# Attention and MLP layer on eight cores: the later heads' first stacks formed by TensorE instead of by transfers

## The chip, the cores and the metric

The kernel runs on all 8 cores of one Trainium2 chip, as one launch. The metric is the device time in microseconds of the slowest core. Two cores share one of the four batch elements and take turns by tiles of 512 rows; no core talks to another.

## The reference

Shapes: x is 4 x 2048 x 256 (f32), 16 heads of 16 columns, hidden width 1024.

```python
x = x + attn(layernorm(x))      # causal softmax attention, 16 heads, scale 1/4, output projection and bias
x = x + ffn(layernorm(x))       # bitlinear to 1024, plus gate * (x v^T fast_b^T u^T); relu; square; bitlinear to 256
# bitlinear(x, w): scale = mean |w| per row; w -> round(w / scale) clipped to -1..1, times scale; x @ w.T
```

## The kernel before

Each core owns two chunks of 512 query rows and sees four chunks of keys. It runs three stages, and each engine has its own instruction list in each: `build_qkv` (norm, projections), `build_attention`, `build_mlp`.

**Parts.** `build_qkv` evicts q and k transposed into `parts`: tile m of chunk n is 128 rows (64 rows for each row half r, ordered as 16 columns by 4 head pairs y) by 512 columns, once as a high part (0) and once as a low part (1). These `parts` lie in the memory that `probs`, the ring of exponentials, takes later, so exponentials wait until the parts are read.

**Stacks.** A score needs a stack: for each row half r, 48 rows that hold three slots of 16 (combinations of high and low parts, `Q_PART` and `K_PART`), then marks for the causal mask, then two rows for the row maximum. `Stacks` exist for the early heads (units 0, 1) and the later heads (units 2, 3). `load_stacks` (L688 and on, DMA issue at L701) fills one entry of `LOADS` with six transfers from SBUF to SBUF of 128 KB, all on SP's queue. `LOADS` has 12 entries: three for each of (first chunk, early), (first chunk, later), (second chunk, early), (second chunk, later). SP issues LOADS[3:6] (18 transfers, later heads, first chunk) after the first stage and before it goes through the plan; LOADS[8], LOADS[9] follow row store 0 and LOADS[10:12] follow row store 1 (`AFTER_ROWS`).

**Plan.** `plan()` writes out one order of events that all engines of the attention stage follow. An *item* (`form_max`, L1393) is a set of score matmuls into a slot of `ps_m` for the row maximum, reduced by VectorE (L1198, L1205, L1209); there are two slots. After the last item of a task, VectorE finds and splits the maximum, TensorE turns it (`turn_max`, L1377, event "rows"), ScalarE copies it (L1152), and SP stores it into the stack (`store_rows`, L1053). A *bank* is one score matmul set (`scores`, L1409) into one of the three banks of `ps_s`, taken by ScalarE's exponential (L1142). *Values* (L1436) multiply with v. `RING_USES` numbers the uses of the three banks of `ps_s`.

**The opening.** Before the first bank, the plan has 28 items (`OPENING`): items 0 to 9 belong to task 0 and 10 to 19 to task 1 (early heads), items 20 to 27 to task 2 (later heads, first chunk). Behind each item TensorE issues filling matmuls (`fill`, L347): two per item, six more ahead of a row turn, 16 behind item 27. Row turn 0 follows item 12, row turn 1 follows item 22. The first item of a task waits for its stacks (`stack_in`), item 20 also for the later heads' marks. The first bank waits for row store 0.

Of the kernel before, what the change touches and what calls it, by code (L numbers as in the profile page):

```python
# [6 lines left out]
F32R = mybir.dt.float32r  # L7
# [35 lines left out]
ROW = 64  # L43
Q_PART = [0, 1, 0]
K_PART = [0, 0, 1]
# [81 lines left out]
OPENING = MAX_END[1] + 8  # L127


SPOTS = 4  # L130
# [72 lines left out]


RING_USES = {event: i for i, event in enumerate(event for event in plan() if event[0] in ("bank", "rows"))}


# [65 lines left out]
class Lead:  # L273
# [17 lines left out]
    def take_rooms(self, nc, ctx, keep):  # L291
# [4 lines left out]
        with ExitStack() as prep:  # L296
            self.late = LateWeights(nc, prep, ctx)
        self.xn, x1 = t.sb("mxn", [P, TT, DIM], side=right), t.sb("x10", [P, TT, DIM], side=right)
        self.o_t = t.sb("o_t", [P, 2, KD, CH], F32R, side=right)
# [300 lines left out]
class Shared:  # L600

    def __init__(self, nc, ctx, sems):
        t = Tensors(nc, ctx, sems)
        with ExitStack() as room:
            self.x = [Tensors(nc, room, sems).sb(f"x{i}", [P, TT, DIM]) for i in (2, 3)]
        self.early = Stacks(t, [0, 1], "left")
        self.probs = t.sb("probs", [P, RING, GH, CH])
        self.vs = t.sb("vs", [P, KT, HEADS, VW])
# [8 lines left out]
        self.early_marks, self.late_marks = t.sem("early_marks"), t.sem("late_marks")  # L617
        self.stack_in = {stack: t.sem(f"stack_in{stack[0]}_{stack[1][0]}") for stack in sorted({stack_of(load) for load in LOADS})}
# [4 lines left out]
        flat_probs = self.probs[:].rearrange("p a b s -> p (a b s)")  # L623
        self.parts, at = [], 0
        for n in range(NKC):
            size = len(tiles_of(n)) * PARTS * CH
            self.parts.append(flat_probs[:, at:at + size].rearrange("p (m a s) -> p m a s", a=PARTS, s=CH).bitcast(F32R))
            at += size
# [18 lines left out]

AFTER_ROWS = {0: [LOADS[8], LOADS[9]], 1: LOADS[10:12]}

# [36 lines left out]


def load_stacks(sp, sh, load):  # L688

    what, c, units = load  # L690
    stacks = sh.stacks(units[0])
    n, m = (SHARERS * c, 0) if what == "q" else (c, KD)
    m += units[0] // 2
    tile = sh.parts[n][:, tiles_of(n).index(m)]
# [55 lines left out]
def build_qkv(nc, io, keep, scr, sh, sems):  # L750

    with ExitStack() as ctx:
# [5 lines left out]
        norm = Norm(t, "attn")  # L758
        w_qkv_in, w_o_in = t.sb("w_qkv_in", [P, KD, 3 * DIM], side="right"), t.sb("w_o_in", [P, KD, DIM], side="right")
        w_qkv_loaded, w_o_loaded = t.sem("w_qkv_in"), t.sem("w_o_in")  # L760
# [154 lines left out]
        def scalar(act):  # L915

            def set_values(first, end):

                return act.copy(vs[:, first:end].rearrange("p j h e -> p (j h) e"),
                                ones[:].rearrange("p (o e) -> p o e", o=1).to_broadcast([P, (end - first) * HEADS, VW]))  # L920

            act.wait_ge(ones_set, 1)
            set_values(0, KT // 2)
# [23 lines left out]
            def body(n, used, u, left):  # L947
# [72 lines left out]
def build_attention(nc, io, keep, scr, sh, lead, sems):  # L1020

    with ExitStack() as ctx:
# [18 lines left out]
        def sync(sp):  # L1041
# [82 lines left out]
        def scalar(act):  # L1124
# [4 lines left out]
            def exponentials(s, bank):  # L1129

                if bank == 0:
# [3 lines left out]
                    if s in (0, 3):  # L1135
                        for units in ((0, 1), (2, 3)):

                            act.wait_ge(stack_in[s // 3, units], 16 * STACK)
# [28 lines left out]
            for what, x in PLAN:  # L1167
                if what == "bank":
                    exponentials(*x)
                elif what == "rows":  # L1170
                    take_rows(x)
# [183 lines left out]
        def tensor(pe):  # L1355
# [8 lines left out]
            def await_bank(use):  # L1364
# [4 lines left out]
                return use % BANKS  # L1369

            def turn_max(k):

# [6 lines left out]
            def form_max(y):  # L1379
# [442 lines left out]
```

## Time and profile before

| | us |
|---|---|
| median of 3 runs | 380.49 |
| the three runs | 379.78, 380.49, 403.85 |
| the profiled execution | 376.63 |
| span of its slowest core (core 3) | 374.9 |
| spans of the eight cores | 363.9 to 374.9 |
| TensorE busy / VectorE / ScalarE / GpSimd | 335.5 / 286.5 / 216.1 / 60.3 |

The rows further down come from the profiled execution. Times are microseconds from the start of the core's span unless they are marked ns; PE is TensorE, PEld its weight loads, DVE is VectorE, ACT is ScalarE, SP issues transfers, L701 is line 701 of the kernel before. The clock is given as a share of 2.4 GHz: 1.00 is the upper level, 0.50 the lower (1.2 GHz), and values between are a mix over the stretch. Ends of matmuls are modelled, so the start of the next one tells more than the end of the last.

### The profile page before, as it was taken

The numbers are of one execution on the slowest core, as the hardware profiler recorded it, in microseconds if no ns is written. First come the engines' busy times: TensorE is split into PE (matmuls) and PEld (weight loads), VectorE is DVE, ScalarE is ACT, GpSimd is POOL, SyncE is SP. The second block draws the span as 40 slices with busy tenths as digits, with TensorE's granted clock in tenths as the row PEclk, the third lists the DMA queues.
The fourth block names the chain that finished last, engine by engine and source line by source line (L and its number), as shares of the span: only waits on it lengthen the run. The fifth ranks groups of instructions, "written<-read, shape, count | busy, mean of one in ns | idle before, by whom it ended". The sixth has DMA issues, their size and how long they took to land.

```text
span 374.9 us, 7102 instructions; the slowest of 8 cores (363.9 to 374.9 us)
## 1 busy us (share of the span) xinstructions
PE 335.5 (90%) x2761; PEld 196.7 (52%) x2761; DVE 286.5 (76%) x628; ACT 216.1 (58%) x396; POOL 60.3 (16%) x72
## 2 busy tenths in 40 slices
PE   7598989931999999999999999999999997959995
PEld 2487864520555544454345444444444455839884
DVE  4869849950667799999999999999497835465742
ACT  6663320000025688888888888888875755552570
POOL 5000000000001011210001001000146110272290
PEclk9799999985795799999999999999999999898999
DMA  7869999987292000010000000400174000130101
GB/s 176 194 89 122 135 136 137 104 138 139 53 136 37 1 32 3 31 32 4 30 3 3 31 1 4 123 32 3 23 195 153 0 2 3 49 93 3 56 0 58
DMA packets 19846, 24.00 MB, mean 64 GB/s; under 512 B 6216, under 2 KB 12200, under 8 KB 19652
## 3 DMA queue, kind: packets, MB, share of 16 engines
q1 hardware_dynamic: 19812, 23.54, 33.6%
q8 instruction: 22, 0.36, 0.4%
q14 instruction: 12, 0.10, 0.1%
HBM read 10.57 MB, written 3.33 MB: 37 GB/s over the span
## 4 chain that ended last, share of the span: by engine, by line
PE 62%; DVE 13%; DMA 12%; SPq 6%; ACT 3%; issue 2%; POOLq 1%; POOL 0%; DVEq 0%; ACTq 0%
PE ps_acc L1436 19%; PE ps_s L1409 15%; PE ps_m L1393 9%; DMA ks<-probs 6%; SPq L701 4%; PE ps_acc L347 3%; DMA r_in<-r_scr 2%; DMA w_qkv_in<-in_L_attn_W_attn 2%; PE ps_acc L1692 2%; DVE sums_masked L1205 2%; DVE maxes L1198 2%; DVE xn_t L580 1%; DVE probs L889 1%; PE ps_s L1692 1%; PE ps_m L1468 1%
## 5 line engine op out<-in xcount | busy, mean ns | idle before, releaser
L1142 ACT ACTIVATE probs<-ps_s 128x512 f32<-128x512 f32 x288 | 155.5, 596 | 52.2 <-PE ps_s L1409 48.6
L1198 DVE TENSOR_REDUCE maxes<-ps_m 128x2 f32<-128x1024 f32 x80 | 96.7, 1220 | 19.4 <-PE ps_m L1393 18.8
L1436 PE MATMUL ps_acc<-probs,vs 128*32 128x256 f32 (+1 forms) x1280 | 93.7, 376 | 2.3 <-ACT acc_sb L1165 1.9
L1393 PE MATMUL ps_m<-ks,qs 56*128 56x512 f32 (+3 forms) x416 | 67.7, 369 | 17.1 <-DMA ks<-probs 14.2
L1205 DVE CUSTOM_DVE_ANT_0 sums_masked<-ps_m,window 128x512 f32<-128x512 f32 (+1 forms) x128 | 73.2, 620 | 10.4 <-PE ps_m L1393 8.9
L1409 PE MATMUL ps_s<-qs,ks 58*128 58x512 f32 (+3 forms) x384 | 77.5, 422 | 0.0
L1409 PEld LDWEIGHTS ps_s<-qs,ks 58*128 58x128 f32 x384 | 36.5, 190 | 54.5 <-ACT probs L1142 47.6
L1113 POOL TENSOR_SCALAR_AFFINE_SELECT probs<-probs 128x512 f32<-128x512 f32 x32 | 20.9, 665 | 266.0 <-ACT probs L1142 266.0
L1393 PEld LDWEIGHTS ps_m<-ks,qs 56*128 56x128 f32 x416 | 38.7, 195 | 32.2 <-issue 18.4
L1436 PEld LDWEIGHTS ps_acc<-probs,vs 128*32 128x32 f32 x1280 | 27.0, 109 | 38.8 <-issue 24.5
L1152 ACT CAST max_rows<-ps_s 32x128 fp32r<-32x128 f32 x8 | 2.0, 247 | 50.0 <-PE ps_s L1377 49.9
L1595 POOL TENSOR_TENSOR hid<-square,hid 128x512 fp32r<-128x512 f32 x16 | 24.0, 1522 | 28.1 <-DVE square L1606 24.1
L347 PE MATMUL ps_acc<-w_o 128*128 128x512 f32 x82 | 28.2, 454 | 0.0
L1606 DVE TENSOR_TENSOR square<-relu 128x512 f32<-128x512 f32 x12 | 13.1, 1095 | 7.0 <-ACT relu L1665 6.5
L347 PEld LDWEIGHTS ps_acc<-w_o 128*128 128x128 f32 x82 | 14.2, 202 | 6.8 <-issue 3.5
L227 PE MATMUL ps_qk<-xn_t,w_qkv 128*128 128x512 f32 x24 | 10.9, 453 | 4.8 <-DVE xn_t L580 4.8
L1665 ACT ACTIVATE relu<-ps_s 128x512 f32<-128x512 f32 x16 | 9.5, 596 | 8.2 <-PE ps_s L229 6.7
L228 PE MATMUL ps_s<-mxn_t,w 128*128 128x512 f32 x32 | 12.6, 395 | 0.0
L227 PE MATMUL ps_s<-mxn_t,w 128*128 128x512 f32 x32 | 12.6, 395 | 0.0
L229 PE MATMUL ps_s<-mxn_t,w 128*128 128x512 f32 x32 | 12.6, 395 | 0.0
L951 ACT ACTIVATE probs<-ps_qk,b_qk 128x512 fp32r<-128x512 f32 x12 | 8.0, 684 | 8.0 <-PE ps_qk L229 8.0
L889 DVE SCALAR_TENSOR_TENSOR probs<-ps_qk,b_qk,probs 128x512 fp32r<-128x512 f32 x12 | 8.4, 746 | 4.3 <-ACT probs L951 4.3
(144 smaller groups left out, 393.1 us busy)
## 6 DMA issues: line engine op xcount, KB each, us to landing
ks<-probs SPq DMA_DIRECT2D x48, 128.0 KB, 13.4
qs<-probs SPq DMA_DIRECT2D x24, 128.0 KB, 10.4
x<-in_x SPq DMA_DIRECT2D x4, 512.0 KB, 8.1
o_scr<-acc_sb SPq DMA_DIRECT2D x8, 256.0 KB, 2.3
ks<-k_marks_scr SPq DMA_DIRECT2D x4, 320.0 KB
latent<-in_L_ffn_w_fc SPq DMA_DIRECT2D x1, 1024.0 KB, 6.3
mx<-in_x SPq DMA_DIRECT2D x2, 512.0 KB, 8.2
o_in<-o_scr SPq DMA_DIRECT2D x4, 256.0 KB
```

The source lines that it names most:

```text
L227: pe.matmul(out, sh, mh, start=start, stop=False)
L347: pe.matmul(bank, w_o[:, 0, 0, 0:P], w_o[:, 0].rearrange("p k d -> p (k d)"), start=True, stop=True, skip_group_check=True)
L701: sp.dma_start(dst.bitcast(F32), tile[r * P // 2:(r + 1) * P // 2, part].bitcast(F32)).then_inc(sh.stack_in[stack_of(load)], 16)
L1113: pool.affine_select(out=tile, in_=tile, compare_op=ALU.is_ge, fill=0.0, base=0, pattern=[[0, GH], [1, P]], channel_multiplier=-1).then_in ...
L1142: act.activation(probs[:, s % RING, bank], ps_s[:, use % BANKS], ACT.Exp).then_inc(ring_taken, 1)
L1198: last = dve.tensor_reduce(most[:, :, p, t, spot], ps_m[:, 2 * slot:2 * slot + 2], AX.X, ALU.max)
L1205: last = dve.tensor_tensor_reduce(sums_masked[:, use % SLOTS, r, 0:width], ps_m[:, 2 * slot + r, 0:width], window[:, windowed(t):windowed( ...
L1393: last = pe.matmul(ps_m[:, 2 * slot + r, col:col + width], stacks.q[c][rows, stacks.at(u, p), tt * P:(tt + 1) * P], stacks.k[rows, stacks. ...
L1409: last = pe.matmul(ps_s[:, place, col:col + width], stacks.k[rows, stacks.at(u, p), j * P:(j + 1) * P], stacks.q[c][rows, stacks.at(u, p), ...
L1436: last = pe.matmul(ps_acc[h * VW:(h + 1) * VW, q0 + a - col:q0 + b - col], vs[:, j, GH * u + h], probs[:, s % RING, h, a:b], start=(s in T ...
L1595: pool.tensor_tensor(hid[:, 1, m], square[:, m], hid[:, 0, m].bitcast(F32), ALU.subtract).then_inc(low_done, 1)
L1606: dve.tensor_tensor(square[:, m], relu[:, m], relu[:, m], ALU.mult).then_inc(dve_squared, 1)
```

## The change

The stacks of LOADS[3:6] are no longer filled by transfers. A selection matrix of zeros and ones (`turner`) is built by ScalarE in the first stage, after chunk 0, in the place of the raw qkv weights. In the attention stage, behind each of items 0 to 11, TensorE multiplies a part with the matrix (two matmuls, high and low part, into one bank of `ps_s`), so that the 48 rows of each half stand in the stack's order; ScalarE copies both halves into the stack. Items 0 to 11 have one filling matmul instead of two. Item 20 waits for the last of these copies (`ring_taken`) instead of a transfer's semaphore. `LOADS[8:12]` (24 transfers, second chunk) are issued where LOADS[3:6] were, ahead of the whole plan, and `AFTER_ROWS` is gone. `Q_PART` has another order of the same terms. The first bank of the ring that exponentials take still waits for the early stacks.

```diff
-Q_PART = [0, 1, 0]
+Q_PART = [1, 0, 0]
+TURNS = (1 + SHARERS) * GH
-    got = [event for y in range(by[0]) for event in max_events(y)]
+    got = [event for y in range(by[0]) for event in max_events(y) + [("turn", y)] * (y < TURNS)]
-RING_USES = {... if event[0] in ("bank", "rows"))}
+RING_USES = {... if event[0] in ("bank", "rows", "turn"))}
-AFTER_ROWS = {0: [LOADS[8], LOADS[9]], 1: LOADS[10:12]}
+TURNED = [(load, y) for load in LOADS[3:6] for y in range(GH)]
+TURNER_GROUPS, TURNER_ONES = 19, [((1, 3), 0), ((5, 7), 1), ((11, 12), 0), ((15, 16), 1)]
+TURN_FROM = {("q", 0): 0, ("q", 1): 11, ("k", 0): 1, ("k", 1): 9}
+def turner_of(sh, what, part, y):
+    first = TURN_FROM[what, part]
+    return sh.turner[:, first:first + 2 * GH].rearrange("p g (d y) -> p y (g d)", y=GH)[:, y]
 # build_qkv, ScalarE
+            def build_turner():
+                act.wait_ge(weights_split, 1)
+                halves = [keep["ident"][:, r * ROW:(r + 1) * ROW].rearrange("p (o s) -> p o s", o=1) for r in range(2)]
+                act.activation(sh.turner[:, 0:TURNER_GROUPS], halves[0].to_broadcast([P, TURNER_GROUPS, ROW]), ACT.Copy,
+                               scale=0.0).then_inc(sh.turner_set, 1)
+                act.wait_ge(sh.turner_set, 1)
+                for (first, end), r in TURNER_ONES:
+                    last = act.copy(sh.turner[:, first:end], halves[r].to_broadcast([P, end - first, ROW]))
+                last.then_inc(sh.turner_set, 1)
                 if left >= 2:
                     norm.take_root(act, n + 2)
+                if n == 0:
+                    build_turner()
 # build_attention, SP
-            for load in LOADS[3:6]:
+            for load in LOADS[8:12]:
                 load_stacks(sp, sh, load)
                 if what == "rows":
                     store_rows(x)
-                    for load in AFTER_ROWS.get(x, []):
-                        load_stacks(sp, sh, load)
 # build_attention, ScalarE
+            def take_turned(i):
+                (what, c, units), y = TURNED[i]
+                use = RING_USES["turn", i]
+                act.wait_ge(ring_filled, use + 1)
+                for r in range(2):
+                    rows = slice(ROW * r, ROW * r + TERMS)
+                    dst = sh.later.q[c][rows, y] if what == "q" else sh.later.k[rows, y, c * CH:(c + 1) * CH]
+                    last = act.copy(dst, ps_s[rows, use % BANKS])
+                last.then_inc(ring_taken, 1)
 # build_attention, TensorE
+            def turn_part(i):
+                load, y = TURNED[i]
+                n, m = source_of(load)
+                bank = await_bank(RING_USES["turn", i])
+                if i == 0:
+                    pe.wait_ge(sh.turner_set, 2)
+                for part in range(PARTS):
+                    last = pe.matmul(ps_s[:, bank], turner_of(sh, load[0], part, y), sh.parts[n][:, tiles_of(n).index(m), part],
+                                     start=(part == 0), stop=(part == PARTS - 1), skip_group_check=True)
+                last.then_inc(ring_filled, 1)
-                    pe.wait_ge(stack_in[stack_for(u, c)], 16 * STACK)
+                    if stack_for(u, c) in stack_in:
+                        pe.wait_ge(stack_in[stack_for(u, c)], 16 * STACK)
+                    else:
+                        pe.wait_ge(ring_taken, RING_USES["turn", TURNS - 1] + 1)
-                        fill(pe, keep["w_o"], ps_acc[:], ITEM_FILLS if x + 1 < OPENING else LAST_FILLS)
+                        fill(pe, keep["w_o"], ps_acc[:], 1 if x < TURNS else ITEM_FILLS if x + 1 < OPENING else LAST_FILLS)
+                elif what == "turn":
+                    turn_part(x)
```

## Rows read from the trace of the kernel before

**Rows 1.** Spans and mean granted TensorE clock, by core
```profile
core 3: 374.9 us, clock 0.941
...
core 5: 363.9 us, clock 0.948
...
core 7: 374.6 us, clock 0.936
```

**Rows 2.** Chain that ended last, core 3: start us, us, what
```profile
70.67 22.01 DMA ks<-probs
```

**Rows 3.** TensorE's timeline, core 3: start, us, line, out<-in, count [idle before <-releaser]
```profile
53.88 0.50 PE L1393 MATMUL ps_m<-ks,qs 56*128 56x512 f32 x2 [1.32 <-DMA qs<-q_marks_scr]
...
54.98 0.50 PE L1393 MATMUL ps_m<-ks,qs 56*128 56x512 f32 x2
...
65.56 0.50 PE L1393 MATMUL ps_m<-ks,qs 56*128 56x512 f32 x2
...
70.57 0.50 PE L1393 MATMUL ps_m<-ks,qs 56*128 56x384 f32 x4
...
92.77 0.79 PE L1393 MATMUL ps_m<-ks,qs 56*128 56x512 f32 x2 [14.15 <-DMA ks<-probs]
...
100.16 0.50 PE L1393 MATMUL ps_m<-ks,qs 56*128 56x384 f32 x4
...
105.09 3.93 PE L347 MATMUL ps_acc<-w_o 128*128 128x512 f32 x16
108.95 0.51 PE L1409 MATMUL ps_s<-qs,ks 58*128 58x512 f32 x2
```

**Rows 4.** Stretches, core 3: length, engines' busy us, then clock, DMA share, GB/s
```profile
53.88:67.98 14.10, 13.74 (x64) 6.69 (x64) 13.45 (x38) 0.00 (x0) 0.00 (x0) 1.00 1.03 132
...
108.95:128.00 19.05, 18.06 (x138) 9.82 (x137) 14.09 (x42) 11.01 (x21) 1.94 (x4) 0.64 0.34 41
```

**Rows 5.** SP's timeline, core 3: transfers issued, with the time of issuing
```profile
53.54 3.81 SPq L701 DMA_DIRECT2D qs<-probs  x6
57.39 14.47 SPq L701 DMA_DIRECT2D ks<-probs  x12
71.91 2.50 SPq L1053 DMA_DIRECT2D qs<-max_rows  x2
```

**Rows 6.** Stretches again: two of core 3, then one of core 7
```profile
92.00:98.00 6.00, 5.23 (x14) 2.77 (x15) 3.62 (x11) 0.00 (x0) 0.00 (x0) 0.50 0.48 120
98.00:101.50 3.50, 3.50 (x19) 2.30 (x19) 1.46 (x7) 0.25 (x1) 0.00 (x0) 0.87 0.00 0
...
100.30:104.00 3.70, 3.70 (x19) 2.16 (x18) 1.24 (x5) 0.26 (x1) 0.00 (x0) 0.74 0.00 1
```

**Rows 7.** ScalarE's timeline, core 3, first stage
```profile
16.78 3.59 ACT L919 COPY vs<-ones 128x4096 f32<-128x4096 f32 x1
...
27.79 0.20 ACT L500 ACTIVATE root_attn<-var_attn 128x4 f32<-128x4 f32 x1 [2.98 <-DVE var_attn L471]
...
31.25 1.08 ACT L572 CAST xn_t<-ps_t 128x512 fp32r<-128x512 f32 x2 [0.91 <-PE ps_t L979]
```

**Rows 8.** VectorE's timeline, core 3, first stage
```profile
33.65 1.28 DVE L580 TENSOR_TENSOR xn_t<-ps_t,xn_t 128x512 fp32r<-128x512 f32 x2
```

**Rows 9.** TensorE's timeline, item 20 and first score of core 7, then core 5
```profile
93.82 0.79 PE L1393 MATMUL ps_m<-ks,qs 56*128 56x512 f32 x2 [14.63 <-issue]
...
111.00 0.51 PE L1409 MATMUL ps_s<-qs,ks 58*128 58x512 f32 x2
...
83.45 0.79 PE L1393 MATMUL ps_m<-ks,qs 56*128 56x512 f32 x2 [6.61 <-issue]
...
100.48 0.51 PE L1409 MATMUL ps_s<-qs,ks 58*128 58x512 f32 x2
```

**Rows 10.** TensorE's timeline, core 3: eight value matmuls in the slow stretch and behind it
```profile
118.50 1.08 PE L1436 MATMUL ps_acc<-probs,vs 128*32 128x256 f32 x8
...
128.81 0.64 PE L1436 MATMUL ps_acc<-probs,vs 128*32 128x256 f32 x8
```

More of the change, by code:

```diff
@@ L202, in plan @@
     return got
-RING_USES = {event: i for i, event in enumerate(event for event in plan() if event[0] in ("bank", "rows"))}
+RING_USES = {event: i for i, event in enumerate(event for event in plan() if event[0] in ("bank", "rows", "turn"))}
 def banks_taken(s):
@@ L297, in take_rooms @@
             self.late = LateWeights(nc, prep, ctx)
+        t.sb("behind_turner", [P, KD * 3 * DIM], side=right)
         self.xn, x1 = t.sb("mxn", [P, TT, DIM], side=right), t.sb("x10", [P, TT, DIM], side=right)
@@ L606, in __init__ @@
         self.early = Stacks(t, [0, 1], "left")
+        with ExitStack() as room:
+            self.w_qkv_in = Tensors(nc, room, sems).sb("w_qkv_in", [P, KD, 3 * DIM], side="right")
+        self.turner = t.sb("turner", [P, KD * 3 * DIM // ROW, ROW], F32R, side="right")
+        self.turner_set = t.sem("turner_set")
+        with ExitStack() as room:
+            all_parts = Tensors(nc, room, sems).sb("parts", [P, RING * GH * CH], F32R)
         self.probs = t.sb("probs", [P, RING, GH, CH])
@@ L617, in __init__ @@
         self.early_marks, self.late_marks = t.sem("early_marks"), t.sem("late_marks")
-        self.stack_in = {stack: t.sem(f"stack_in{stack[0]}_{stack[1][0]}") for stack in sorted({stack_of(load) for load in LOADS})}
+        self.stack_in = {stack: t.sem(f"stack_in{stack[0]}_{stack[1][0]}") for stack in sorted({stack_of(load) for load in LOADS if load not in LOADS[3:6]})}
         self.l_done, self.v_copied = t.sem("l_done"), t.sem("v_copied")
@@ L621, in __init__ @@
         self.masked, self.window_set = t.sem("masked"), t.sem("window_set")
-        flat_probs = self.probs[:].rearrange("p a b s -> p (a b s)")
         self.parts, at = [], 0
@@ L626, in __init__ @@
             size = len(tiles_of(n)) * PARTS * CH
-            self.parts.append(flat_probs[:, at:at + size].rearrange("p (m a s) -> p m a s", a=PARTS, s=CH).bitcast(F32R))
+            self.parts.append(all_parts[:, at:at + size].rearrange("p (m a s) -> p m a s", a=PARTS, s=CH))
             at += size
@@ L685, with source_of @@
 STACK = (1 + SHARERS) * len(PLACES)
+def source_of(load):
+    what, c, units = load
+    n, m = (SHARERS * c, 0) if what == "q" else (c, KD)
+    return n, m + units[0] // 2
+def turner_of(sh, what, part, y):
+    first = TURN_FROM[what, part]
+    return sh.turner[:, first:first + 2 * GH].rearrange("p g (d y) -> p y (g d)", y=GH)[:, y]
 def load_stacks(sp, sh, load):
@@ L691, in load_stacks @@
     stacks = sh.stacks(units[0])
-    n, m = (SHARERS * c, 0) if what == "q" else (c, KD)
-    m += units[0] // 2
+    n, m = source_of(load)
     tile = sh.parts[n][:, tiles_of(n).index(m)]
@@ L758, in build_qkv @@
         norm = Norm(t, "attn")
-        w_qkv_in, w_o_in = t.sb("w_qkv_in", [P, KD, 3 * DIM], side="right"), t.sb("w_o_in", [P, KD, DIM], side="right")
+        w_qkv_in, w_o_in = sh.w_qkv_in, t.sb("w_o_in", [P, KD, DIM], side="right")
         w_qkv_loaded, w_o_loaded = t.sem("w_qkv_in"), t.sem("w_o_in")
@@ L1136, in exponentials @@
                         for units in ((0, 1), (2, 3)):
-                            act.wait_ge(stack_in[s // 3, units], 16 * STACK)
+                            if (s // 3, units) in stack_in:
+                                act.wait_ge(stack_in[s // 3, units], 16 * STACK)
                 use = RING_USES["bank", (s, bank)]
@@ L1169, in scalar @@
                     exponentials(*x)
+                elif what == "turn":
+                    take_turned(x)
                 elif what == "rows":
@@ L1369, in await_bank @@
                 return use % BANKS
+            def turn_part(i):
+                load, y = TURNED[i]
+                n, m = source_of(load)
+                bank = await_bank(RING_USES["turn", i])
[5 more added lines that the diff above has]
+                last.then_inc(ring_filled, 1)
             def turn_max(k):
@@ L1507, in tensor @@
                     if x < OPENING:
-                        fill(pe, keep["w_o"], ps_acc[:], ITEM_FILLS if x + 1 < OPENING else LAST_FILLS)
+                        fill(pe, keep["w_o"], ps_acc[:], 1 if x < TURNS else ITEM_FILLS if x + 1 < OPENING else LAST_FILLS)
+                elif what == "turn":
+                    turn_part(x)
                 elif what == "rows":
```

## Prediction

> **What bounds the kernel now.** I read the spans of the eight cores first. Core 3 is the slowest with 374.9 us, core 7 is close to it and core 5 is 11 us ahead [rows 1]. So something that differs from core to core sets the end. The chain that ended last on core 3 holds one long transfer piece, 22.01 us of `ks<-probs` up to 92.68 us [rows 2]. The PE timeline shows the place: TensorE works through the opening's items from 53.88 us, has nothing after about 78.6 us, and starts item 20 (the first of the later heads) at 92.77 us after 14.15 us idle, released by that transfer [rows 3]. On core 7 the same gap is 14.63 us, on core 5 it is 6.61 us [rows 9].
>
> Is this wait on the path to the end, or is it taken up later? From the first score matmul to the end core 3 needs 374.9 - 108.95 = 265.95 us, core 7 374.6 - 111.00 = 263.6 us, core 5 363.9 - 100.48 = 263.4 us [rows 1, 3, 9]. Core 5 reaches its first score 8 to 10 us earlier and ends that much earlier, so what the opening gains arrives at the end.
>
> **Removed: the wait.** Item 20 no longer waits for stack loads but for the last turn's copies. The last turn follows item 11, and eight items lie between. Gain 14.15 us on core 3. Item 20 still waits for the later heads' marks. Their transfers are issued right before the first of the 18 loads, at 53.54 us [rows 5]; even with the 22.01 us that the slowest stack load took from issue to landing [rows 2] they are in by 75.6 us, ahead of item 20 (about 80.7 us after the change). I take no wait there.
>
> **Removed: the slow clock behind the wait.** Items 20 to 22 with row turn 1 take 100.16 - 92.77 = 7.39 us. The same pieces of work, items 10 to 12 with row turn 0, take 70.57 - 65.56 = 5.01 us at the full clock [rows 3]. TensorE stood idle before, and its clock was at the lower level (1.2 GHz). Without the idle stretch the difference, 2.38 us, goes too. Floor 0 (the clock falls anyway), ceiling 2.4.
>
> **Added on TensorE: twelve turns.** Items 0 to 11 lose one filling matmul each and gain two of 128x512, so one more each. Sixteen fills take 108.95 - 105.09 = 3.86 us, 0.24 us each [rows 3]. A plain item with two fills takes TensorE 54.98 - 53.88 = 1.10 us [rows 3]; the mean of the twelve is 14.10 / 12 = 1.175 us [rows 4], because VectorE holds it up at some (13.45 of 14.10 us busy) and two of twelve have more matmuls. With 0.24 more, TensorE needs 1.34 us at ten items and about 1.45 at two, 16.3 us together, and VectorE's hold-ups disappear below that. Cost 16.3 - 14.1 = 2.2 us. Floor: 1.0 us, if half of it fills pauses. The turner's columns are read four elements apart, which no weight load of before shows. If such a load cost a second matmul's time each (0.24 more for 24 matmuls), 5.8 us would come on top: ceiling 8 us. I take the price of the fills, whose weights are as large, since weight loads run beside matmuls in every row.
>
> **Added on ScalarE: 24 copies of 48x512 from PSUM.** The nearest row casts two tiles of 128x512 from PSUM in 1.08 us [rows 7], so a turn costs ScalarE about 1.1 us, 13 us in all, in a stretch where it stands idle, beside TensorE's 1.34 us per item and with three banks between. Hidden; were it 1.4 us a turn it would pace the twelve, 16.8 us, 0.5 us more than above.
>
> **Added on ScalarE in the first stage: the turner.** One activation over 19 x 64 = 1216 columns: 3.59 us for 4096 columns [rows 7] gives 1.1 us; four small copies of 64 to 128 columns, 0.3 us each as an estimate from the same row with its start; about 2.4 us. It stands behind the root at 27.79 us, ending 30.4. The two evictions behind it, before the split copies at 31.25 us, move back and the split copies start near 31.7. Who waits is VectorE's subtraction at 33.65 us, which needs ScalarE's copy [rows 8]; ready at 32.8. Hidden with 0.9 us left. Without that cover it would cost up to 2.4 us.
>
> **Moved: 24 stack loads ahead of row store 0.** Before, SP issued 18 loads (later heads, first chunk), then row store 0 at 71.91 us, then 12 loads, then row store 1 and 12 more. Now the 18 are gone and the 24 of the second chunk stand ahead of row store 0. The first score matmul needs row store 0. The 18 issues took 3.81 + 14.47 us, the last 12 of them at 1.2 us each [rows 5]: the queue is full. 24 at that pace end at 57.4 + 18 x 1.2 = 79 us, so row store 0 goes out at about 79 us, not at 72, and its data lie behind all 24. When would they land? Core 3's transfers die out at 98.0 us with 30 loads issued since 53.54; in 92 to 98 us 120 GB/s flow although only 0.48 of the engines are busy, and nothing after [rows 6]. A load is 128 KB; at the 132 GB/s of the first twelve items [rows 4] it is 0.99 us. Six loads fewer: 98.0 - 5.9 = 92.1 us. Core 7 has its queue empty at about 100.3 [rows 6], so 94.4 us. Hidden on core 3 by 2 us (its first score is at 94.6 us, below), on core 7 barely. Floor: no wait; ceiling: it lands when the 30 loads did, 98.0 (core 3) and 100.3 (core 7), a wait of 3.4 and 5.1 us.
>
> The Trainium skill (DMA: Bandwidth & Descriptors, Queues, rings and completion order, and the section on the semaphore's 16) says that each engine takes its descriptors in ring order, and that a transfer is complete only when the slowest of its engines has finished. By it the half of the engines that lags decides, as the 0.48 share agrees, and row store 0 lands at the very end of the 24 loads, which is the late row store among the rivals.
>
> **The sum.** First score of core 3: 108.95 - 14.15 - 2.38 + 2.2 = 94.6 us. Span: 374.9 - 14.3 = 360.6 us. Core 7: items 20 to 22 follow 93.82 with the slow clock too (allowed 3 us); 374.6 - 14.6 - 3.0 + 2.2 = 359.2. Core 5: about 363.9 - 6.6 - 2.4 + 2.2 = 357.1. The cores move together, core 3 stays last. Around its span the profiled execution has 376.63 - 374.9 = 1.7 us: 362.3 us. The median of before's runs is 380.49, 3.9 above the profiled execution. If that offset is longer waits for these loads, it goes with them; if not, it stays: 362.3 to 366.2. I take 365, nearer the upper end, since no row shows where the offset lies.
>
> **Rivals.**
> - *The forecast*, wait gone and nothing in its place: 362 to 367 us. Chance 0.60.
> - *Row store 0 comes late.* For it: it now stands behind six more loads than before, and the queue was full. Against it: in all six loads fewer were issued by then than by 98 us. Wait of 2 to 6 us at the first score: 367 to 371 us. Chance 0.12.
> - *A second slow-clock stretch goes as well.* From 108.95 to 128 us the mean clock is 0.64 [rows 4], and eight value matmuls take 1.08 us where they take 0.64 a little later [rows 10]. The lower level holds for (1 - 0.64) / 0.5 x 19.05 = 13.7 us, which would shrink to 8.1; VectorE and ScalarE give back some of it, so 4 us: 361 us and down to 359. For it: it might be an echo of the idle stretch. Against it: core 5 idles half as long, and the scores start there as everywhere with VectorE drained and TensorE in gaps. Chance 0.13.
> - *The turn becomes the opening's bound* (strided weights or slow copies): 3 to 6 us more, 368 to 371. Chance 0.05.
> - *No gain that can be told.* Stack traffic holds up the opening as before: row store 0 lands after 94.6 + 7 = 101.6 us on core 3, which needs the transfers from 53.5 us on, 5.1 MB at 132 GB/s for 38.6 us, to run at 106 GB/s. About 375 us. Chance 0.07.
> - *Slower.* The same mechanism with its turning point at 94.6 + 14.3 = 108.9 us: landing later than that loses. For 2% it must land at 116.5 us, 37 us after its issue, where the slowest load of before needed 22.01 [rows 2]. 388 us. Chance 0.03.
>
> **How the numbers follow.** A measurement of this kernel tells about 2% from no change, so 372.9 us is the border. Faster by over 2%: 0.60 + 0.12 + 0.13 + 0.05 = 0.90, less a little for sums of two of them, 0.89. Within 2%: 0.08. Slower: 0.03. The range takes the second slow stretch at its low end, 359, and late rows or dear turns at the high end, 371.
>
> **What would show it.** In the changed profile: no gap in TensorE's timeline before the first item of task 2 (right) or one ended by marks (wrong); the first score at about 94.6 us on core 3 (90 to 95 elsewhere), and no wait before it on the rows' transfer; items 0 to 11 at 1.34 us; copies at 0.55 us; the turner over by 30.5 us with VectorE's subtraction where it was; a slow-clock stretch still following the first scores; 264 to 266 us from the first score to the end. If the first score is late and TensorE idles between the last fills and it, the moved loads were mispriced. If the tail grows, the opening's gain is given back later.

## The result, and the profile after

| | before | after |
|---|---|---|
| median, us | 380.13 | 363.53 |
| the runs | 379.58, 379.78, 380.49, 403.85 | 362.28, 363.45, 363.62, 365.01 |
| ratio of after to before | | 0.957 [0.952, 0.962] |
| profiled execution / its longest span | 376.63 / 374.9 | 362.28 / 360.6 |
| spans of the eight cores | 363.9 to 374.9 | 354.5 to 360.6 |
| moved by transfers | 24.00 MB | 21.64 MB |

The run of 403.85 us is a disturbed one, and the ratios and intervals, here and below, leave such runs out. The forecast was 365 (359 to 371): the median lies 1.5 us below it, and the change is faster by more than 2%.

Spans by core, after. In the profiled execution core 2 is the slowest, not core 3 [rows 1]:

```profile
core 0: 354.5 us, clock 0.976
...
core 2: 360.6 us, clock 0.957
core 3: 357.1 us, clock 0.967
```

The shares of the chain that ended last, as the page of the profile gives them. Before, they were PE 62%, DMA 12% and SP's queue 6%:

```profile
PE 71%; DVE 16%; DMA 5%; ACT 4%; issue 2%; SPq 1%; POOLq 1%; POOL 0%; DVEq 0%; ACTq 0%
```

TensorE's timeline on core 2, the slowest (columns as in rows 3):

```profile
53.64 0.49 PE L1460 MATMUL ps_m<-ks,qs 56*128 56x512 f32 x2
54.06 0.50 PE L350 MATMUL ps_acc<-w_o 128*128 128x512 f32 x1
54.40 0.64 PE L1430 MATMUL ps_s<-parts,turner 128*128 128x512 f32 x2
54.97 0.50 PE L1460 MATMUL ps_m<-ks,qs 56*128 56x512 f32 x2
...
69.87 0.51 PE L1460 MATMUL ps_m<-ks,qs 56*128 56x256 f32 x4
...
79.77 0.73 PE L350 MATMUL ps_acc<-w_o 128*128 128x512 f32 x2
80.45 0.51 PE L1460 MATMUL ps_m<-ks,qs 56*128 56x512 f32 x2
...
85.47 0.50 PE L1460 MATMUL ps_m<-ks,qs 56*128 56x384 f32 x4
...
90.38 3.92 PE L350 MATMUL ps_acc<-w_o 128*128 128x512 f32 x16
94.23 0.51 PE L1476 MATMUL ps_s<-qs,ks 58*128 58x512 f32 x2
...
96.38 0.50 PE L1460 MATMUL ps_m<-ks,qs 56*128 56x512 f32 x2 [0.41 <-DVE maxes L1255]
...
97.67 0.50 PE L1460 MATMUL ps_m<-ks,qs 56*128 56x512 f32 x2 [0.56 <-DVE maxes L1259]
```

Item 20 (80.45 us) follows its fills with nothing in brackets: the gap of 14.15 us [rows 3] is gone. Items 20 to 22 with the row turn take 85.47 - 80.45 = 5.02 us where they took 7.39. Twelve items with a turn each take 69.87 - 53.64 = 16.23 us, 1.35 each, where they took 14.10 [rows 4]. The first score stands 40.6 us behind item 0, and so it does on all eight cores; on core 3 of before it was 108.95 - 53.88 = 55.1 us. Item 0 itself starts as before, at 51.2 to 53.9 us against 51.2 to 54.5: the turner costs the first stage nothing that shows. Core 3, after:

```profile
52.77 0.50 PE L1460 MATMUL ps_m<-ks,qs 56*128 56x512 f32 x2 [0.72 <-DMA qs<-q_marks_scr]
...
93.36 0.51 PE L1476 MATMUL ps_s<-qs,ks 58*128 58x512 f32 x2
```

Stretches of core 2 after (columns as in rows 4): the twelve items, then what follows the first score.

```profile
53.64:69.87 16.23, 16.23 (x78) 10.99 (x78) 15.05 (x41) 12.77 (x22) 0.00 (x0) 1.00 1.02 131
...
94.23:118.00 23.77, 22.57 (x160) 11.95 (x163) 17.54 (x53) 12.68 (x25) 2.49 (x4) 0.58 0.01 2
...
96.00:104.00 8.00, 6.83 (x43) 3.86 (x47) 7.00 (x24) 5.27 (x11) 0.64 (x1) 0.63 0.02 4
104.00:112.00 8.00, 8.00 (x56) 3.67 (x50) 5.12 (x14) 3.48 (x7) 1.22 (x2) 0.50 0.00 0
```

and the same stretch length behind the first score of core 0, which ends 6.1 us earlier:

```profile
92.37:116.14 23.77, 21.76 (x203) 11.39 (x206) 20.52 (x56) 16.42 (x33) 3.14 (x5) 0.86 0.01 3
```

The second slow-clock stretch, the one behind the first scores, is still there. The share of a stretch at the lower level is (1 - clock) / 0.5. In 23.77 us core 2 spends (1 - 0.58) / 0.5 x 23.77 = 20.0 us at the lower level, core 0 only 6.7 us, and gets through 160 matmuls where core 0 gets through 203. From first score to end core 2 needs 360.6 - 94.23 = 266.4 us and core 0 354.5 - 92.37 = 262.1. That is most of what now separates the cores. In the worst of it (104 to 112 us, clock 0.50) TensorE is busy all the time: at the lower level it is itself the bound, and VectorE and ScalarE are partly idle.

SP's timeline, core 3 (columns as in rows 5):

```profile
53.05 3.72 SPq L724 DMA_DIRECT2D ks<-parts  x6
56.81 6.59 SPq L724 DMA_DIRECT2D qs<-parts  x6
63.45 12.45 SPq L724 DMA_DIRECT2D ks<-parts  x12
75.94 1.42 SPq L1090 DMA_DIRECT2D qs<-max_rows  x2
```

ScalarE and VectorE of core 2, the first stage and one turn's copies; these answer to rows 7 and 8:

```profile
28.94 0.20 ACT L503 ACTIVATE root_attn<-var_attn 128x4 f32<-128x4 f32 x1 [3.22 <-DVE var_attn L474]
29.05 1.20 ACT L949 ACTIVATE turner<-ident 128x1216 fp32r<-128x1216 f32 x1
30.29 0.79 ACT L954 CAST turner<-ident 128x128 fp32r<-128x128 f32 x4
...
55.07 1.17 ACT L1189 CAST qs<-ps_s 48x512 fp32r<-48x512 f32 x2 [3.85 <-PE ps_s L1430]
```

```profile
34.81 1.27 DVE L583 TENSOR_TENSOR xn_t<-ps_t,xn_t 128x512 fp32r<-128x512 f32 x2
```

### The profile page after: what moved, and what is told of

Same layout as the page of the kernel before. It is cut to its first block, busy times and chain, and to the rows that moved or that the text cites. A ratio compares the mean times of both kernels' runs of the same rounds, so it can differ in the third digit from the quotient of the medians.

```text
span 360.6 us, 7140 instructions; the slowest of 8 cores (354.5 to 360.6 us)
## 1 busy us (share of the span) xinstructions
PE 335.2 (93%) x2773; PEld 198.8 (55%) x2773; DVE 288.0 (80%) x628; ACT 231.8 (64%) x425; POOL 62.9 (17%) x72
## 2 busy tenths in 40 slices
DMA packets 18406, 21.64 MB, mean 60 GB/s; under 512 B 5928, under 2 KB 11912, under 8 KB 18212
## 4 chain that ended last, share of the span: by engine, by line
PE 71%; DVE 16%; DMA 5%; ACT 4%; issue 2%; SPq 1%; POOLq 1%; POOL 0%; DVEq 0%; ACTq 0%
PE ps_acc L1503 22%; PE ps_s L1476 17%; PE ps_m L1460 12%; PE ps_acc L350 5%; DVE sums_masked L1255 2%; PE ps_acc L1761 2%; DVE parts L912 2%; DMA r_in<-r_scr 2%; DMA x<-in_x 2%; PE ps_s L1430 2%; DVE stats_attn L465 1%; DVE xn_t L583 1%; PE ps_s L1761 1%; PE ps_m L1535 1%; PE ps_m L1532 1%
## 5 line engine op out<-in xcount | busy, mean ns | idle before, releaser
L1503 PE MATMUL ps_acc<-probs,vs 128*32 128x256 f32 (+1 forms) x1280 | 94.9, 381 | 2.3 <-ACT acc_sb L1213 1.9
L1476 PE MATMUL ps_s<-qs,ks 58*128 58x512 f32 (+3 forms) x384 | 78.4, 426 | 0.0
L1460 PEld LDWEIGHTS ps_m<-ks,qs 56*128 56x128 f32 x416 | 39.2, 198 | 13.7 <-issue 5.1
L350 PE MATMUL ps_acc<-w_o 128*128 128x512 f32 x70 | 23.7, 436 | 0.0
L1675 DVE TENSOR_TENSOR square<-relu 128x512 f32<-128x512 f32 x12 | 13.2, 1096 | 5.9 <-ACT relu L1734 5.4
L350 PEld LDWEIGHTS ps_acc<-w_o 128*128 128x128 f32 x70 | 11.9, 187 | 6.2 <-issue 2.9
L986 ACT ACTIVATE parts<-ps_qk,b_qk 128x512 fp32r<-128x512 f32 x12 | 7.8, 681 | 6.5 <-PE ps_qk L231 6.5
L912 DVE SCALAR_TENSOR_TENSOR parts<-ps_qk,b_qk,parts 128x512 fp32r<-128x512 f32 x12 | 8.3, 745 | 4.0 <-ACT parts L986 4.0
L1200 ACT CAST max_rows<-ps_s 32x128 fp32r<-32x128 f32 x8 | 2.0, 247 | 14.5 <-PE ps_s L1440 14.5
```

The source lines that it names most:

```text
L350: pe.matmul(bank, w_o[:, 0, 0, 0:P], w_o[:, 0].rearrange("p k d -> p (k d)"), start=True, stop=True, skip_group_check=True)
L912: dve.scalar_tensor_tensor(parts[n][:, i, 1], ps_qk[:, m], keep["b_qk"][:, m:m + 1], parts[n][:, i, 0].bitcast(F32), ALU.add, ALU.subtract ...
L1460: last = pe.matmul(ps_m[:, 2 * slot + r, col:col + width], stacks.q[c][rows, stacks.at(u, p), tt * P:(tt + 1) * P], stacks.k[rows, stacks. ...
L1476: last = pe.matmul(ps_s[:, place, col:col + width], stacks.k[rows, stacks.at(u, p), j * P:(j + 1) * P], stacks.q[c][rows, stacks.at(u, p), ...
L1503: last = pe.matmul(ps_acc[h * VW:(h + 1) * VW, q0 + a - col:q0 + b - col], vs[:, j, GH * u + h], probs[:, s % RING, h, a:b], start=(s in T ...
L1675: dve.tensor_tensor(square[:, m], relu[:, m], relu[:, m], ALU.mult).then_inc(dve_squared, 1)
```

## The experiments

One theory and three rivals stand for the 16.6 us and what is left. **Theory A:** the wait before item 20 and the slow clock right behind it are gone, the turns cost 2.2 us of matmuls, and the rest of the change costs nothing. **Rivals:** the gain is partly the reordered transfers (B); a turn costs something else than its two matmuls less one fill (C); the second slow-clock stretch is an echo of the idle one (D). Each kernel below is after's with one edit unless said; ratios are to the kernel before on the same chip, and times on different chips are compared by them.

### The changed kernel again

> The changed kernel again, as the base for the three kernels beside it. Both theories: first scores at 92 to 95 us, spans 354 to 362 us by core, about 363.5 us, 0.957 of the kernel before.

Measured: 363.84 us, ratio 0.959 [0.953, 0.965]. Again the clock is at the lower level behind the first scores, here on core 1:

```profile
104.00:112.00 8.00, 8.00 (x58) 3.77 (x56) 4.49 (x11) 4.22 (x8) 1.22 (x2) 0.50 0.00 0
```

### Putting the wait back

```diff
                         pe.wait_ge(ring_taken, RING_USES["turn", TURNS - 1] + 1)
+                        pe.wait_ge(stack_in[1, (2, 3)], 16 * STACK)
```

> Item 20 also waits until all 24 stack loads have landed, which nothing in the changed kernel needs there. Theory (the gain is the removed wait plus the slow clock behind it, and it arrives at the end whole): the loads land at 86 to 88 us, TensorE stands 5 to 7 us before item 20 (80.5 us), its clock falls, items 20 to 22 take 7 us and not 5, and the end is 7 to 9 us later, 371 to 373 us. Rival 1 (the loads land FIFO late, as I forecast at first, 92 us): 11 us idle, end 13 us later. Rival 2 (the tail takes some of it up): end under 5 us later.

Measured: 376.76 us, ratio 0.995 [0.989, 1.001], from three of ten runs; all ten lie between 373.71 and 381.22, median 379.92. With the turns in place but the wait back, the gain is gone or nearly so. The wait names the last 18 of the 24 loads. TensorE's timeline, core 3, in the slowest of the ten:

```profile
95.59 0.79 PE L1461 MATMUL ps_m<-ks,qs 56*128 56x512 f32 x2 [14.52 <-DMA ks<-parts]
...
112.38 0.51 PE L1477 MATMUL ps_s<-qs,ks 58*128 58x512 f32 x2
```

In the next kernel, on the same chip, core 3's first score comes at 94.74 us; item 0 starts within 0.12 us of the same time in both. So the wait of 14.52 us costs 17.5 us at the first score; the other 3 are the slow clock behind it (0.79 instead of 0.50 in the first row), forecast as 2.4. Nothing of it comes back later: from the first score to the end core 3 needs 379.1 - 112.38 = 266.7 us here and 358.0 - 94.74 = 263.3 us in the next kernel. The loads landed later than this expectation had them (86 to 88 us), so the waits, 10.7 to 14.5 us on the eight cores, and the price came out longer; in the fastest run the loss is some 10 us, near the 7 to 9 expected. That the loss equals the gain is chance, since this wait is for other and more loads than before; what the run shows is the price of a wait at this place.

### The moved transfers alone

```diff
-            for load in LOADS[8:12]:
-                load_stacks(sp, sh, load)
                 if what == "rows":
                     store_rows(x)
+                    for load in AFTER_ROWS.get(x, []):
+                        load_stacks(sp, sh, load)
```

> The turns stay, but the 24 stack loads of the second chunk are issued behind row stores 0 and 1, as in the kernel before. Theory (the moved loads are hidden where they now stand, and would be hidden at the old place too): first score at the same place, 40.6 us behind item 0, the transfers now run at about 73 to 80 us and 86 to 98 us, end within 1 us of 363.8 us. Rival 1 (loads in the path of the rows cost something in the changed kernel): end 2 us or more earlier. Rival 2 (the exponentials of step 3 wait for loads that land about 98 to 100 us): a wait of ScalarE at about 104 us, end later.

Measured: 363.51, ratio 0.961 [0.956, 0.966]; after's interval covers it. TensorE's timeline of core 3:

```profile
54.11 0.49 PE L1462 MATMUL ps_m<-ks,qs 56*128 56x512 f32 x2
...
94.74 0.51 PE L1478 MATMUL ps_s<-qs,ks 58*128 58x512 f32 x2
```

The first score stands 40.6 us behind item 0 as in the changed kernel. Moving the 24 loads ahead of row store 0 neither gains nor costs. Rival B is out for the changed kernel.

The other side of it is the kernel before, with all 42 loads ahead of the plan and no turns:

```diff
-            for load in LOADS[3:6]:
+            for load in LOADS[3:6] + LOADS[8:12]:
                 load_stacks(sp, sh, load)
-                    for load in AFTER_ROWS.get(x, []):
-                        load_stacks(sp, sh, load)
```

> The kernel before with one part of the change alone: all 42 stack loads ahead of the plan, no turns. Theory (row store 0 lies behind them, and the first score waits for it): the queue of transfers runs empty at 53.5 us plus 42 loads, 104 to 109 us on the slower cores; the first score needs it at 109, so it starts 0 to 3 us later than before, end 0 to 3 us later, 380 to 383 us. Rival (each engine of the queue lags by its own amount, and the row store lands with the lagging half): the first score waits until all is empty, end 5 us or more later. Second rival: the 12 loads no longer run beside the first scores and nothing waits, end the same to 0.5 us.

Measured: 380.85 us (383.35 over all ten runs), ratio 1.006 [1.001, 1.011], 2.4 us slower: under 2%, though the interval leaves out 1. Its timeline, core 3, then a stretch of it:

```profile
104.36 3.93 PE L347 MATMUL ps_acc<-w_o 128*128 128x512 f32 x16
108.21 0.51 PE L1407 MATMUL ps_s<-qs,ks 58*128 58x512 f32 x2
```

```profile
108.21:140.00 31.79, 30.33 (x223) 15.07 (x224) 22.99 (x60) 18.27 (x36) 3.12 (x5) 0.62 0.01 3
```

Though row store 0 now stood behind 42 loads there is no wait in front of the first score. Of the change's two parts, the moved loads alone lose a little and the turns bring the gain. The loss lies behind the first scores and goes with the clock: core 3 spends (1 - 0.62) / 0.5 x 31.79 = 24.2 us at the lower level there, where before spent 13.7, and needs 270.1 us from the first score to the end instead of 265.95. Cores 6 and 7 do the same (24 us, 269.8 and 270.1 us). Why the stretch lasts longer was not isolated.

### What is next if the first score comes earlier

```diff
-..., ITEM_FILLS, LAST_FILLS = 18, 8, 2, 16
+..., ITEM_FILLS, LAST_FILLS = 18, 8, 2, 2
```

> Item 27 is followed by 2 filling matmuls and not 16. Theory (row store 0 has landed by 88 us, when the transfers die out, so the 16 fills cover nothing any more): first score 14 x 0.24 = 3.4 us earlier, at 90.8 us, end 3 us earlier, 360.5 us. Rival 1 (row store 0 lands only then): TensorE waits for it before the first score, gain under 1 us. Rival 2 (VectorE is behind and the items after the first score pay): gain 0 to 1.5 us.

Measured: 366.02, ratio 0.964 [0.957, 0.970], from two of four runs: not faster than the changed kernel (0.959), though the first score came 3.2 us earlier behind item 0 on five cores. Core 0 shows a wait that is hidden in the changed kernel:

```profile
91.19 0.50 PE L1476 MATMUL ps_s<-qs,ks 58*128 58x512 f32 x2 [1.27 <-DMA qs<-max_rows]
```

Cores 1 and 3 wait 0.35 and 0.31 us in the same way. So on three cores row store 0 was 2 to 3 us from costing something: the forecast's rival of the late row store lies just behind. And what the opening gained was given back: the slow-clock stretch began some 2 to 5 us earlier on seven cores and took 16.6 us on the average of the cores instead of 14.1. From the first score to the end the cores need 265.4 to 268.9 us, core 1 even 272.5 (263.4 to 267.6 in the changed kernel on this chip).

### What a turn costs, and what its filling matmul does

Four matmuls a turn instead of two:

```diff
+                for _ in range(2):
                     for part in range(PARTS):
                         last = pe.matmul(...)
```

> The changed kernel with each turn's two matmuls issued twice. Theory (a turn matmul costs 0.22 to 0.24 us of TensorE, and items 0 to 11 are paced by TensorE): items 0 to 11 take 1.80 us each, the first score is 24 x 0.23 = 5.4 us later, the end too, 369 us. Rival (the columns read four apart cost more than a fill): over 0.3 us a matmul, 7 us or more.

Measured: 369.64, ratio 0.973 [0.967, 0.979]. Timeline of core 2:

```profile
52.17 0.50 PE L1461 MATMUL ps_m<-ks,qs 56*128 56x512 f32 x2
...
52.95 1.09 PE L1431 MATMUL ps_s<-parts,turner 128*128 128x512 f32 x4
...
98.41 0.51 PE L1477 MATMUL ps_s<-qs,ks 58*128 58x512 f32 x2
```

The first score stands 98.41 - 52.17 = 46.24 us behind item 0, 5.6 more than after: 5.6 / 24 = 0.235 us a matmul, the price of a fill (0.24, [rows 3]). Weights whose columns stand four elements apart cost nothing extra on this path, although the weight loads themselves are longer: 310 ns each (309 in the changed kernel), where those of the fills take 187. They run beside the matmuls. The end moved with it, from a ratio of 0.957 and 0.959 to 0.973, which is 5 to 6 us. Two cores, 5 and 7, lost another 1.4 and 2.8 us: their clock stood at the lower level at the opening's start, core 7's so:

```profile
56.00:62.00 6.00, 6.00 (x16) 3.57 (x16) 2.54 (x5) 1.36 (x3) 0.00 (x0) 0.50 1.05 134
```

No filling matmul in items 0 to 11:

```diff
-fill(..., 1 if x < TURNS else ITEM_FILLS if x + 1 < OPENING else LAST_FILLS)
+fill(..., 0 if x < TURNS else ITEM_FILLS if x + 1 < OPENING else LAST_FILLS)
```

> Items 0 to 11 have no filling matmul beside their turn. Theory (TensorE paces the twelve items at 1.35 us since the change, each matmul of 128x512 costs 0.24 us of it): the twelve take 14.1 to 14.4 us and not 16.2, held by VectorE as before the change; first score and end 2 us earlier, 361.5 us. Rival 1 (ScalarE's copies, 1.17 us a turn, are the pace): the twelve take 14.0 us plus pauses, the same to the eye, but TensorE then waits for ScalarE. Rival 2 (the fills keep the clock up): the clock falls inside the opening and the end is 0 to 6 us later.

Measured: 363.40, 369.00, 369.25 and 371.81 us, so no ratio with an interval. In each of the last three one core is 4.7 us or more behind all the others, at a mean clock of 0.926 to 0.935. In the execution of 369.25 us, core 6, where the clock held:

```profile
51.76 0.49 PE L1460 MATMUL ps_m<-ks,qs 56*128 56x512 f32 x2
...
66.61 0.50 PE L1460 MATMUL ps_m<-ks,qs 56*128 56x256 f32 x4
```

Twelve items take 14.85 us instead of 16.23, and not the 14.1 to 14.4 forecast. A turn's two matmuls now hold TensorE for 0.80 us (core 6, from 52.18 to 52.98 us) where they took 0.57 (core 2 of after, 54.40 to 54.97). A likely reason, which no run isolates, is that the fill had stood beside the turner's longer weight loads. On cores 1, 5 and 7 the first score comes 1.2 to 1.4 us sooner behind item 0; on core 6 only 0.7, since TensorE waits 0.62 us there for row store 0, and cores 0, 2 and 3 wait 1.99, 1.19 and 0.33 us. Core 0, whose item 0 starts at 55.83 us:

```profile
97.10 0.72 PE L1476 MATMUL ps_s<-qs,ks 58*128 58x512 f32 x2 [1.99 <-DMA qs<-max_rows]
```

That is 41.3 us behind item 0, later than the 40.6 of the changed kernel: the late row store is not far off. Core 4 of the same execution, windows:

```profile
68.00:76.00 8.00, 8.00 (x27) 4.39 (x26) 5.51 (x17) 4.72 (x9) 0.00 (x0) 0.50 1.02 107
```

Here the clock stood at the lower level from 57 to 81 us, through most of the opening. The first score came 48.1 us behind item 0 and the core took 367.5 us. TensorE had idled 1.86 us ahead of item 0, for the marks. The fall alone is not the missing fill's doing: with one fill an item it comes too, behind idles of 1.20 us (core 3 of the first kernel with start fills, below) and 3.07 us (core 7 of the one above), but there the clock was back after 3 to 7 us and not after 24. So the single fill that the turns left in each item looks like cheap cover, from few cores. Of rival C, extra matmuls in a turn cost what fills cost, but a turn without its fill gives back less than a fill's time.

### The second slow-clock stretch

Three fills behind each of the first four pairs of banks:

```diff
                 if what == "bank":
                     scores(*x)
+                    if x[0] < 2 and x[1] % 2 == 1:
+                        fill(pe, keep["w_o"], ps_acc[:], 3)
```

> Three filling matmuls behind each of the first four pairs of banks, 12 in all, 2.9 us of matmul, of which the gaps there (0.4, 0.55, 0.4 us) hide some 1.4 us. Theory (the slow-clock stretch behind the first scores comes from TensorE's gaps there): the clock stays at the upper level from 96 to 112 us, cores come together at 354 to 356 us of span, end 2.5 to 5 us earlier, 359 to 361 us. Rival (the clock falls there whatever fills the gaps): clock stretch as before, end 1.5 us later, 365 us.

> The changed kernel with 12 filling matmuls behind the first banks once more, as the base for the two beside it: 358.5 to 360 us, 0.944 of the kernel before, no stretch at the lower clock behind 60 us.

Measured: 358.61 and 358.87, ratios 0.944 [0.939, 0.949] and 0.944 [0.940, 0.949]; against the changed kernel on the same chip the first is 5.2 us less. The windows of core 3 in the first:

```profile
96.00:104.00 8.00, 8.00 (x45) 4.49 (x45) 5.29 (x16) 4.44 (x9) 0.63 (x1) 1.00 0.01 2
104.00:112.00 8.00, 7.67 (x92) 4.33 (x90) 8.00 (x27) 6.63 (x13) 1.22 (x2) 1.00 0.01 2
```

Compare with core 2 of after above: 92 matmuls instead of 56 in the same 8 us, VectorE busy throughout. Behind the first scores the clock stays at the upper level on all eight cores up to 132 us, and in the first execution they need 260.0 to 261.9 us from the first score to the end, where core 0 of after needed 262.1 with 6.7 us at the lower level and core 2 266.4 with 20.0. Twelve matmuls, 12 x 0.24 = 2.9 us of work, save 5 us at the end. Other places still fall: this core stood at the lower level from 57 to 60 us, and in the second execution two cores had 3 to 4 us at the lower level near 260 us, which its expectation ruled out; every kernel here has such stretches between 310 and 347 us too, before included.

The same fills in the kernel before, where the idle stretch remains:

> The kernel before with the twelve filling matmuls behind the first banks. Theory (that slow-clock stretch comes from the gaps at the first scores alone and has nothing to do with the idle stretch ahead): it goes here too, end 4 to 5 us earlier, 375 us, though TensorE still idles 7 to 14 us before item 20. Rival (it is an echo of the idle stretch or needs a long warm run ahead): the clock falls at 113 us as before, end the same or 1.5 us later.

Measured: 374.70 us (375.11 over all four runs), ratio 0.990 [0.984, 0.996], 3.9 us less: under 2%, though the interval leaves out 1. Core 3, timeline and then windows:

```profile
92.36 0.80 PE L1393 MATMUL ps_m<-ks,qs 56*128 56x512 f32 x2 [15.05 <-DMA ks<-probs]
```

```profile
112.00:120.00 8.00, 8.00 (x66) 4.36 (x69) 7.93 (x28) 5.74 (x12) 1.13 (x2) 1.00 0.46 56
120.00:128.00 8.00, 7.66 (x103) 4.24 (x104) 7.97 (x22) 6.27 (x13) 1.36 (x3) 1.00 0.01 2
```

TensorE idles for 15.05 us and the clock is still at the upper level from 112 us on. With after's stretch, which comes without an idle one and is no shorter (13.2 us at the lower level on the average of the cores, 12.3 before), this settles rival D: the second stretch is no echo. It starts where the first scores put gaps of 0.41 and 0.56 us between TensorE's pieces, and filling those places removes it, in both kernels.

### With the clock held, fewer fills ahead of the scores

Two versions: the start fills with `LAST_FILLS` of 4, and the same with the loads behind the row stores (the edit of the moved transfers alone).

> Start fills as in that kernel, and 4 filling matmuls behind item 27 instead of 16. Theory (with the start fills the clock no longer needs the sixteen; what ends the opening next is row store 0 behind the 24 loads, about 91 to 94 us): first score 12 x 0.24 = 2.9 us earlier on cores with quick transfers, held by the row store on the others, gain 0.5 to 2.5 us against the start fills alone, with a wait on the rows' transfer of 0.5 to 2 us on the slowest core. Rival (the sixteen keep the clock up): a stretch at 0.50 comes back and the end is 3 us later.

> As the one before, and the 24 loads stand behind row stores 0 and 1 again. Theory (the loads ahead of row store 0 cost nothing under sixteen fills, but do once those are gone): no wait before the first score on any core, first score 37.7 us behind item 0 everywhere, 2.9 us less than with the start fills alone, 355.5 to 357 us. Rival 1 (the loads beside the first scores then hold up step 3): ScalarE waits for a stack at about 103 us and the gain is lost. Rival 2: clock as in the kernel beside it.

Measured: 355.41 us, ratio 0.935 [0.929, 0.941] for the first, from three of seven runs (354.82 to 355.41; all seven go up to 371.29, median 361.60), and 356.82, 0.941 [0.935, 0.946] for the second, whose six runs stay within 355.48 to 359.73. The first score came 37.9 us behind item 0 on all cores of both, without a wait: the wait for row store 0 that the first expectation had did not come, and moving the loads behind the row stores brought nothing. Both ratios beat the changed kernel's; their intervals overlap with each other and, the first by a hair, with the start fills alone (0.944). In the profiled execution of the first, one core had a late stretch at the lower level, which the second did not show. Windows of core 2, first version:

```profile
270.00:276.00 6.00, 6.00 (x22) 3.02 (x22) 1.38 (x2) 1.09 (x2) 0.00 (x0) 0.50 0.00 0
```

and second version:

```profile
270.00:276.00 6.00, 6.00 (x56) 2.32 (x59) 5.90 (x11) 5.59 (x11) 0.00 (x0) 1.00 0.00 0
```

That core took 361.1 us, the others of its execution 351 to 354.5. It stood at the lower level from 256 to 280 us; core 1 of the kernel with two last fills did from 263 to 280 us. Three more of the first version's seven runs took 361.6 us or more, so that it is the better version in use is not shown. What starts the stretch stays open.

## Why the prediction held, and where it missed

- **Wait and slow clock behind it, 14.15 + 2.4 us.** Held. Item 20 starts without a wait, also without one for the marks, items 20 to 22 with the turn take 5.02 us (forecast 5.01), and with the wait put back the loss is the wait plus 3 us.
- **Turns, 2.2 us.** Held: 16.23 - 14.10 = 2.1 us. The choice between 0.24 us and twice that for strided weights was the right one, and the run with four matmuls shows it. The reason given, that weight loads run beside matmuls, fits; that these loads are longer (310 ns) was not foreseen and did not matter.
- **ScalarE.** A turn's two copies take 1.17 us (forecast 1.1), hidden in 1.35 us per item. The turner took 1.20 + 0.79 = 2.0 us (forecast 2.4) and VectorE's subtraction comes 34.81 - 28.94 = 5.87 us behind the root where it came 33.65 - 27.79 = 5.86 us behind it [rows 7, 8]: hidden.
- **First score.** Forecast 94.6 us on core 3, 40.7 us behind item 0; measured 93.36 us, 40.6 us behind item 0, which itself started 1.1 us sooner than in the trace of before. The gain arrives at the end: from first score to end the cores need 262.1 to 267.3 us, forecast 264 to 266. The spread is a little wider than the forecast's three cores showed, and it follows the length of the low-clock stretch.
- **Row store 0, forecast at 79 us.** Missed by 3 us. The step priced SP's issue at 1.2 us for each of the last 18 loads, the pace of the last twelve before. On core 3 they took (6.59 + 12.45) / 18 = 1.06 us each; on core 2 the last 12 took 9.73 us, 0.81 each. Row store 0 went out at 75.94 us on core 3 and 72.84 us on core 2.
- **End of the transfers, forecast 92.1 (core 3) and 94.4 us (core 7).** Missed by 4 to 6 us: both stopped near 88 us. The term was "six loads less", 5.9 us, subtracted from the end of before, and it left the start and the pace as they were. Measured from item 0, which was over 1 us sooner on both cores, the misses are some 3 and 5.5 us. On core 3 the rest is the pace: SP issued without a real pause in both kernels, and the transfers moved 128 GB/s before and 139 after. Their windows, before and then after:

```profile
53.50:98.00 44.50, 29.57 (x133) 15.44 (x134) 28.62 (x86) 0.25 (x1) 0.00 (x0) 0.82 0.84 128
```

```profile
53.50:88.30 34.80, 34.63 (x170) 21.23 (x169) 32.94 (x97) 14.45 (x26) 0.00 (x0) 1.00 0.86 139
...
86.00:88.00 2.00, 2.00 (x14) 0.90 (x10) 2.00 (x8) 0.00 (x0) 0.00 (x0) 1.00 0.45 132
88.00:90.00 2.00, 2.00 (x11) 1.20 (x11) 2.00 (x4) 0.00 (x0) 0.00 (x0) 1.00 0.05 16
```

  At 128 GB/s the 139 x 34.8 = 4840 KB of after would have taken 37.8 us, 3 us more. Why the pace differed stays open; no run tested it. The result did not hang on it, as the run with the loads behind the rows shows. The forecast's margin of 2 us on core 3 was 5 us here (88.3 to 93.36 us), but the runs with two last fills and with no fill show margins of under 3 us, down to none, on other cores: that it cost nothing was in part luck. In these rows the share of busy engines drops to 0.45 while 132 GB/s flow, so some engines finish before others. The Trainium skill (DMA: Bandwidth & Descriptors, Queues, rings and completion order) has each engine work through its own ring, which agrees; the late row store that the prediction named beside it did not come about in the changed kernel, and showed only where fills were taken out of the opening.
- **"Core 3 stays last."** Missed: core 3's span is 357.1 us, core 2's 360.6. That the span of the slowest is the forecast number (360.6) to the digit is luck: core 3 did 3.5 us better than forecast (1.2 at the first score, 2.3 behind it), and core 2's longer stretch at the low clock took its place. The order of cores is now set mostly by that stretch and no longer by the wait. Core 5 shows it too: forecast 357.1, measured 359.9, with 17 us at the lower level.
- **Offset between profiled execution and median.** Forecast 2.7 us, chosen from 0 to 3.9; it is 363.53 - 362.28 = 1.25 us. The choice of the upper end was wrong by 1.4 us, which is the distance of the median from the forecast. That the offset was longer waits for the same loads was only argued.
- **The second slow stretch** (rival that it goes as well, 0.13). It stayed, as the forecast had it, and is no echo, as its argument from core 5 had it; the price was set at 4 us, and removing the stretch brought 5.2 us in the changed kernel and 3.9 in the one before.

## What to carry to other kernels

When cores differ by how long they wait for the same transfers, put each core's end beside the time at which its wait ended: if the difference carries through, the whole wait is worth its length, plus the work behind it that runs at the lower clock. Small reorderings between partitions that hold up TensorE can be cheaper as matmuls with a 0/1 matrix than as transfers; count TensorE's price (here two matmuls more and one filling matmul less each) against a wait that is on the path. Look at the granted clock behind every start of a stage before shortening its lead-in: 2.9 us of filling matmuls in the gaps brought 5 us here, while taking 3 us of fills away ahead of them brought nothing, and even with the clock held no more than 2 to 3.5 us, with overlapping intervals and late stretches at the lower level in one of two versions.

## What the runs showed of the hardware that was not expected

- **Gaps of about half a microsecond can cost a long stretch at the lower clock.** Behind the first scores TensorE was busy 6.83 of 8 us (96 to 104 us, core 2) and the clock still fell; in the next 8 us it was busy throughout and stayed at 0.50. The Trainium skill (TensorE: Matmul & The Clock Gate, Part 1: The HAM clock gate) says that the level depends on how busy TensorE has lately been. That agrees with the fall; how long the return takes differed from core to core here, 6.7 us at the lower level on core 0 and 20.0 us on core 2.
- **Busy work does not always bring the clock back soon.** Without the one fill an item, one core ran the opening at 0.50 for some 24 us although TensorE was busy 8.00 of 8 us; the fall had followed an idle of 1.86 us. In three kernels single cores fell to the lower level between 256 and 280 us, for 3 to 24 us. Neither was explained.
- **Strided weights load longer, but beside the matmuls.** 128 columns four elements apart took 310 ns to load and 187 ns where they lie together, and a matmul cost 0.235 us all the same where others kept TensorE busy.
- **A longer queue ahead of a small transfer need not delay it to any effect.** With 42 loads ahead of row store 0 instead of 18 there was still no wait before the first score, 54.8 us behind item 0 on core 3 against 55.1; the time lost in that kernel lay behind it.
